# A second fold on GpSimd ahead of a VectorE reduction, in the first attention of a four-layer kernel

## The chip, the cores and the metric

The kernel runs on one core of a Trainium2 chip, as one launch. The metric is device time in microseconds (us), lower is better. The engines are named as the profile names them: PE is TensorE (matmuls), PEld its weight loads, DVE is VectorE, ACT is ScalarE, POOL is GpSimd, SP is the engine that issues the DMAs. Each engine works through its own instructions in order and waits on semaphores for the others.

## The reference, cut to what matters

Four layers follow each other, each with a layer norm ahead of it and one behind it: an attention, a feed-forward part with mixing over time, a second attention, and a mixture of experts. The change is in the first attention alone:

```
Q = einsum('bmd,hdk->bhmk', x, P_q);  K, V likewise       # b=8, m=512, d=128, h=16, k=64
logits = einsum('bhmk,bhnk->bhmn', Q, K) * sqrt(64)
logits = where(causal, logits, -inf)
key_weights = softmax(logits, axis=-1)
o = einsum('bhmm,bhmv->bhmv', key_weights, V)             # only the diagonal of the weights
y = einsum('bhmv,hdv->bmd', o, P_o)
```

The unusual line is the one before the last: of each 512 x 512 matrix of weights only the diagonal is used. So for each token and head the kernel needs three numbers: the maximum of its row of logits, the sum of the row's exponentials, and the exponential that stands on the diagonal. The weight is the third divided by the second.

## The kernel before, in words

The first attention goes through the batch in eight turns, b = 0 to 7. A turn takes the 16 heads as eight pairs c and the 512 tokens as four tiles t of 128, and its unit of work is one pair and one tile: unit u = 4c + t, 32 units in a turn, 256 in the stage. A unit's scores are 128 tokens by 128, 256, 384 or 512 keys (as t is 0, 1, 2 or 3), for both heads of the pair. Turns 0, 1 and 7 are written out, turns 2 to 6 are one loop; all engines walk through the same units.

For each unit the engines hand over in this order:

- PE computes the scores into one of three PSUM buffers (L1428).
- DVE adds the mask, takes the row minimum of the negated sums, and writes them to `probs` in SBUF, one instruction for each head of the pair (L1080). `probs` has four slots, so unit u waits until POOL has read unit u - 4 (semaphore `unit_diag`).
- ACT makes the exponentials in place and sums each row (L766).
- POOL multiplies the diagonal 128 x 128 block of both heads with the identity matrix, so that in each row only the diagonal element is left (`on_diag`, 256 columns, L642), and then adds the right half of each head's 128 columns to the left half, into `diag_parts` (2 x 64 columns, L647). The add waits for the multiplication (`unit_diag`) and, for the slot it writes, for a DVE reduction two pairs back (`diag_ok`).
- Once for each pair DVE sums what is left: the reduction L1068 takes the four units of a pair (4 tiles x 2 heads x 64 columns) to 8 numbers per partition. The reduction for pair c - 1 stands on DVE behind unit 4c + 2; the one for the last pair stands at the turn's end, followed by the reciprocal and the products that make the weights (L1091 to L1098).

Between the units stand steps that a table (`plan`) gives to each unit, among them the projections q, k and v for the next pairs, the spreading of the weights of the batch element before (`vw`, L1039, on DVE, behind a PE matmul), the copies of k on DVE (L1047) and q and v on ACT, and the layer norms. POOL has a part in the norms: `rstds` (L625) raises the variance to the power -1/2. The one for the next turn stands on POOL ahead of unit 19, and DVE needs it for `xn` (L975) behind unit 21; the one for the norm behind an earlier element stands ahead of unit 6 (from turn 2 on). At the beginning of turns 2 to 7 PE multiplies the weighted values of the element two turns back with the output projection (L1379), eight matmuls for the eight pairs, in sixteen instructions.

Behind the last turn POOL has another `rstds`, for the first norm of the next layer, and DVE writes that layer's first `xn`.

## Time and profile before

| what | value |
|---|---|
| runs before | 1589.3 us median of 3 (1582.15 to 1590.95) |
| the profiled execution's own time | 1589.16 us |
| its span in the trace | 1587.4 us |
| busy over the span | PE 89%, DVE 66%, ACT 55%, POOL 35% |
| mean granted PE clock | 0.883 of full speed |

The profiled execution stands within 0.2 us of the median of the runs, and 1.8 us of it lie outside the span. A share of busy time is a mean over four quite different layers; the first attention fills the first third of the span, to about 527 us, and POOL is busy mostly there and in the last layer. A row of the timeline gives start and length in us, engine, line, operation, output and inputs, the shape written and read, how many instructions were merged, and in brackets the engine's idle time before it with what ended it.

### The profile page before, as it was taken

Reading aid. Unit: us, or ns where it says so; the run is one execution under the profiler, and the core shown is the slowest. Engines: PE = TensorE matmul, PEld = TensorE weight load, DVE = VectorE, ACT = ScalarE, POOL = GpSimd, SP = SyncE. Lnnn points to the kernel's source line nnn. Section 1 sums busy time; section 2 is a strip of 40 time slices with the busy share of each in tenths; the row PEclk is TensorE's granted clock in tenths of the full one; section 3 lists DMA queues with packets and bytes.
Section 4 is the critical chain, followed back from the end, with each engine's and each line's share of the span. In section 5 each row is a group of like instructions: output and inputs, shape, how many; then the busy total and the mean of one; then the engine's idle time right before and its main releaser. Section 6 shows DMA issues by size and latency. Waiting matters only on the chain.

```text
span 1587.4 us, 32098 instructions
## 1 busy us (share of the span) xinstructions
PE 1413.1 (89%) x10666; PEld 843.3 (53%) x10666; DVE 1055.4 (66%) x3037; ACT 867.1 (55%) x1995; POOL 563.3 (35%) x738
## 2 busy tenths in 40 slices
PE   5888899898999886898998999999977999999997
PEld 3444444444444454555555555555545777777775
DVE  4877877868778786555646546665426676766765
ACT  4876766867668321354545445454455555455553
POOL 2765755756557341000000000000002455555555
PEclk9899999999999996577768768787788999999999
DMA  7100000000000020000000000000000000000000
GB/s 148 15 12 1 1 1 0 0 0 0 0 0 1 1 70 1 3 3 2 3 2 3 3 3 3 3 4 2 3 2 2 1 7 7 7 4 3 7 7 13
DMA packets 40265, 13.81 MB, mean 9 GB/s; under 512 B 23440, under 2 KB 39836, under 8 KB 40148
## 3 DMA queue, kind: packets, MB, share of 16 engines
q1 hardware_dynamic: 40148, 12.27, 3.4%
q8 instruction: 71, 1.16, 0.3%
q14 instruction: 46, 0.38, 0.1%
HBM read 9.64 MB, written 2.10 MB: 7 GB/s over the span
## 4 chain that ended last, share of the span: by engine, by line
PE 44%; issue 23%; POOL 15%; DVE 13%; ACT 3%; SPq 1%; POOLq 1%; DMA 0%; ACTq 0%; DVEq 0%
POOL act_lo L706 7%; PE proj_ps L1550 7%; POOL on_diag L642 5%; PE proj_ps L1339 5%; PE unit_ps L1593 4%; PE unit_ps L1589 4%; PE proj_ps L1341 3%; PE proj_ps L1340 3%; PE proj_ps L1379 3%; PE unit_ps L1428 2%; DVE negmax L1211 2%; POOL diag_parts L647 2%; PE score_ps L1593 2%; PE score_ps L1589 2%; DVE qa L1175 1%
## 5 line engine op out<-in xcount | busy, mean ns | idle before, releaser
L766 ACT ACTIVATE probs<-probs,negmax 128x128 f32<-128x128 f32 (+3 forms) x512 | 282.3, 554 | 75.7 <-DVE negmax L1080 75.4
L642 POOL TENSOR_TENSOR on_diag<-probs,ident 128x256 f32<-128x256 f32 x256 | 188.9, 738 | 172.9 <-ACT probs L766 170.7
L1211 DVE TENSOR_REDUCE negmax<-unit_ps 128x2 f32<-128x768 f32 (+3 forms) x160 | 132.6, 848 | 143.7 <-PE unit_ps L1593 143.7
L706 POOL TENSOR_TENSOR act_lo<-act_s,act_hi 128x512 fp32r<-128x512 f32 x128 | 164.0, 1289 | 145.3 <-ACT act_hi L911 145.0
L873 ACT ACTIVATE pt<-unit_ps 128x256 f32<-128x256 f32 (+1 forms) x192 | 114.3, 632 | 134.4 <-PE unit_ps L1593 131.9
L1080 DVE CUSTOM_DVE_ANT_0 probs<-unit_ps,mask_row 128x128 f32<-128x128 f32 (+3 forms) x352 | 154.2, 485 | 34.6 <-PE unit_ps L1428 30.1
L1428 PE MATMUL unit_ps<-k_all,q_all 64*128 64x128 f32 (+3 forms) x704 | 140.4, 492 | 19.2 <-DVE k_all L1047 12.7
L625 POOL TENSOR_TENSOR prstd<-pvar,power 128x4 f32<-128x4 f32 x32 | 32.3, 1008 | 322.1 <-DVE pvar L961 322.1
L1292 DVE TENSOR_TENSOR act_f<-silu,unit_ps 128x512 f32<-128x512 f32 x144 | 97.4, 685 | 73.5 <-ACT silu L927 68.7
L1589 PE MATMUL unit_ps<-sub_bf 32*128 32x96 bf16 (+3 forms) x2816 | 116.2, 221 | 33.4 <-DVE qa L1175 26.4
L927 ACT ACTIVATE silu<-unit_ps 128x512 f32<-128x512 f32 x144 | 85.2, 597 | 110.3 <-PE unit_ps L1341 101.9
L625 POOL TENSOR_TENSOR rstd<-var,power 128x4 f32<-128x4 f32 x32 | 32.4, 1013 | 308.1 <-DVE var L961 307.7
L1589 PEld LDWEIGHTS unit_ps<-sub_bf 32*128 32x128 bf16 x2816 | 82.5, 107 | 109.1 <-issue 56.2
L1550 PE MATMUL proj_ps<-pt,va 128*32 128x512 f32 (+3 forms) x1024 | 126.4, 602 | 2.6 <-DVE ao L1186 2.6
L1211 DVE TENSOR_REDUCE negmax<-score_ps 128x2 f32<-128x256 f32 (+2 forms) x96 | 71.8, 776 | 84.6 <-PE score_ps L1593 84.5
L647 POOL TENSOR_TENSOR diag_parts<-on_diag 128x128 f32<-128x128 f32 x256 | 117.4, 459 | 22.9 <-POOL on_diag L642 5.6
L1339 PE MATMUL unit_ps<-xt_hi,e_hi 128*128 128x512 f32 x288 | 116.8, 406 | 1.6 <-DVE wr_lo L1256 1.6
L1339 PE MATMUL proj_ps<-xt_hi,w_hi 128*128 128x512 f32 x192 | 95.8, 499 | 23.1 <-DVE xt_lo L984 12.1
L1340 PE MATMUL unit_ps<-xt_lo,e_hi 128*128 128x512 f32 x288 | 114.2, 397 | 0.0
L1341 PE MATMUL unit_ps<-xt_hi,e_lo 128*128 128x512 f32 x288 | 114.1, 396 | 0.0
L1428 PEld LDWEIGHTS unit_ps<-k_all,q_all 64*128 64x128 f32 x704 | 57.5, 193 | 87.8 <-issue 57.0
L911 ACT CAST act_hi<-act_s 128x512 fp32r<-128x512 f32 x128 | 78.5, 618 | 42.8 <-DVE act_s L1299 40.9
(232 smaller groups left out, 3205.8 us busy)
## 6 DMA issues: line engine op xcount, KB each, us to landing
x<-in_L_attn_x SPq DMA_DIRECT2D x8, 256.0 KB, 4.4
out<-x SPq DMA_DIRECT2D x8, 256.0 KB, 2.3
qa<-negmax_rows SPq DMA_DIRECT2D x64, 8.0 KB
w_raw<-in_L_attn_P_q SPq DMA_DIRECT2D x1, 512.0 KB, 4.5
w_raw<-in_L_attn_P_k SPq DMA_DIRECT2D x1, 512.0 KB, 6.4
w_raw<-in_L_attn_P_v SPq DMA_DIRECT2D x1, 512.0 KB, 7.5
po_raw<-in_L_attn_P_o SPq DMA_DIRECT2D x1, 512.0 KB, 4.3
e_more<-in_L_ffn_Wg SPq DMA_DIRECT2D x4, 128.0 KB, 2.4
```

The costliest lines, as they stand in the source:

```text
L642: nc.gpsimd.tensor_tensor(on_diag[:, u % 2], probs[:, u % NP, :, P * t:P * (t + 1)], ident[:].unsqueeze(1).broadcast_to([P, 2, P]), ALU.mu ...
L647: nc.gpsimd.tensor_tensor(diag_parts[:, c % 2, t], on_diag[:, u % 2, :, 0:P // 2], on_diag[:, u % 2, :, P // 2:P], ALU.add).then_inc(s["di ...
L706: nc.gpsimd.tensor_tensor(act_lo[:, n % NA, i], (act_s if n else act_f)[:, i], act_hi[:, n % NA, i].bitcast(F32), ALU.subtract).then_inc(s ...
L766: nc.scalar.activation(probs[:, u % NP, i, 0:w], probs[:, u % NP, i, 0:w], ACT.Exp, bias=negmax[:, t, 2 * c + i:2 * c + i + 1], scale=-1.0 ...
L1080: v.tensor_tensor_reduce(probs[:, u % NP, i, 0:w], score_units[u % NU][:, i, 0:w], mask_row[:, T - w:T], -1.0, BEYOND, ALU.add, ALU.min, n ...
L1211: v.tensor_reduce(negmax[:, t, GH * g + 2 * pair:GH * g + 2 * pair + 2], fill_ps(2 * (SLOTS * g + u))[:, :, at:at + P * (t + 1)], AX_X, AL ...
L1339: mm(dst, lhs[0], rhs[0], start=start, stop=False, skip_group_check=True)
L1340: mm(dst, lhs[0], rhs[1], start=False, stop=False, skip_group_check=True)
L1341: return mm(dst, lhs[1], rhs[0], start=False, stop=stop, skip_group_check=True)
L1428: ins = mm(score_units[u % NU][:, i, 0:w], q_all[rows, c % 2, P * t:w], k_all[rows, c % 2, 0:w], start=True, stop=True, skip_group_check=True)
L1550: ins = mm(proj_ps[1][SLOT * i:SLOT * (i + 1), P * j:T], va[:, j, GH * g + i], pt[:, g % 2, i, j, P * j:T], start=j == 0, stop=j == NT - 1 ...
L1589: mm(unit[:, i, mask_at + cols.start:mask_at + cols.stop], sub_bf[rows, 0, part], sub_bf[rows, mask, part, cols], start=start and r == 0, ...
```

## The change

`diag_parts` becomes half as wide (32 columns for each tile and head instead of 64). POOL gets one more instruction for each unit: an add, in place, of the right half of `on_diag` onto the left (128 columns, the size of the add that was there), with a semaphore of its own, `diag_fold`. The add into `diag_parts` then waits for it and takes half of what it took, 64 columns. DVE's reduction L1068 reads 256 columns per partition instead of 512; its place and its waits stay.

```
-            diag_parts = sb("diag_parts", [P, 2, NT, 2, P // 2])
+            diag_parts = sb("diag_parts", [P, 2, NT, 2, P // 4])
...
+            "diag_fold": [(0, PAIRS * NT), (0, 0), (0, 0), (0, 0)],
...
                 pool.wait_ge(s["unit_diag"], level("unit_diag", 0, b, u + 1))
+                half = on_diag[:, u % 2, :, 0:P // 2]
+                nc.gpsimd.tensor_tensor(half, half, on_diag[:, u % 2, :, P // 2:P], ALU.add).then_inc(s["diag_fold"], 1)
+                pool.wait_ge(s["diag_fold"], level("diag_fold", 0, b, u + 1))
                 if c >= 2 or not isinstance(b, int) or b > 0:
                     pool.wait_ge(s["diag_ok"], level("diag_ok", 0, b, 0) + (c - 1))
-                nc.gpsimd.tensor_tensor(diag_parts[:, c % 2, t], on_diag[:, u % 2, :, 0:P // 2], on_diag[:, u % 2, :, P // 2:P],
+                nc.gpsimd.tensor_tensor(diag_parts[:, c % 2, t], on_diag[:, u % 2, :, 0:P // 4], on_diag[:, u % 2, :, P // 4:P // 2],
                                         ALU.add).then_inc(s["diag_sum"], 1)
```

The order on PE, DVE, ACT and SP is unchanged. POOL's is longer by one instruction for each unit. In turn 0 this is POOL around the norm for turn 1, which stands ahead of unit 19 (the row `rstd`): first before, units 17 and 18, the norm, unit 19.

```order
L642 TENSOR_TENSOR on_diag<-probs,ident 128x256 [waits diag_sum,unit_exp]
L647 TENSOR_TENSOR diag_parts<-on_diag 128x128 [waits diag_ok,unit_diag]
L642 TENSOR_TENSOR on_diag<-probs,ident 128x256 [waits diag_sum,unit_exp]
L647 TENSOR_TENSOR diag_parts<-on_diag 128x128 [waits diag_ok,unit_diag]
L625 TENSOR_TENSOR rstd<-var,power 128x4 [waits ln_var]
L642 TENSOR_TENSOR on_diag<-probs,ident 128x256 [waits diag_sum,unit_exp]
L647 TENSOR_TENSOR diag_parts<-on_diag 128x128 [waits diag_ok,unit_diag]
```

And the same place on POOL in the changed kernel, unit 18, the norm and unit 19 (its lines are numbered one to four higher, L643 for L642, L651 for L647, L626 for L625; L647 is the new fold there).

```order
L643 TENSOR_TENSOR on_diag<-probs,ident 128x256 [waits diag_sum,unit_exp]
L647 TENSOR_TENSOR on_diag<-on_diag 128x2x64 [waits unit_diag]
L651 TENSOR_TENSOR diag_parts<-on_diag 128x64 [waits diag_ok,diag_fold]
L626 TENSOR_TENSOR rstd<-var,power 128x4 [waits ln_var]
L643 TENSOR_TENSOR on_diag<-probs,ident 128x256 [waits diag_sum,unit_exp]
L647 TENSOR_TENSOR on_diag<-on_diag 128x2x64 [waits unit_diag]
L651 TENSOR_TENSOR diag_parts<-on_diag 128x64 [waits diag_ok,diag_fold]
```

Ahead of the norm stand 19 units with three instructions instead of two. At the end of turn 7 POOL's last rows of the stage are these before: unit 31, the norm of the next layer, and a memset of that layer.

```order
L642 TENSOR_TENSOR on_diag<-probs,ident 128x256 [waits diag_sum,unit_exp]
L647 TENSOR_TENSOR diag_parts<-on_diag 128x128 [waits diag_ok,unit_diag]
L642 TENSOR_TENSOR on_diag<-probs,ident 128x256 [waits diag_sum,unit_exp]
L647 TENSOR_TENSOR diag_parts<-on_diag 128x128 [waits diag_ok,unit_diag]
L625 TENSOR_TENSOR rstd<-var,power 128x4 [waits ln_var]
L664 MEMSET xt_pad 128x2 [waits proj,proj_v]
```

And the same end of POOL's stage in the changed kernel.

```order
L643 TENSOR_TENSOR on_diag<-probs,ident 128x256 [waits diag_sum,unit_exp]
L647 TENSOR_TENSOR on_diag<-on_diag 128x2x64 [waits unit_diag]
L651 TENSOR_TENSOR diag_parts<-on_diag 128x64 [waits diag_ok,diag_fold]
L626 TENSOR_TENSOR rstd<-var,power 128x4 [waits ln_var]
L668 MEMSET xt_pad 128x2 [waits proj,proj_v]
```

What follows the last unit, on POOL and on DVE, stands behind one more POOL instruction of that unit.

## Rows read from the trace of the kernel before

**Rows 1.** Busy time by stretch: stretch, length, PE, PEld, DVE, ACT, POOL, clock, DMA
```profile
240.00:300.00 60.00, 53.52 (x218) 25.43 (x214) 46.45 (x172) 42.33 (x138) 36.65 (x61) 0.97 0.00 0
```

**Rows 2.** Groups by shape, DVE: total busy us, mean ns | idle before
```profile
L1068 DVE TENSOR_REDUCE diag<-diag_parts 128x8 f32<-128x512 f32 x64 | 43.3, 676 | 18.0 <-POOL diag_parts L647 18.0
...
L1274 DVE TENSOR_REDUCE rank<-above 128x32 f32<-128x256 f32 x8 | 3.4, 420 | 0.3
```

**Rows 3.** Groups by shape, POOL
```profile
L642 POOL TENSOR_TENSOR on_diag<-probs,ident 128x256 f32<-128x256 f32 x256 | 188.9, 738 | 172.9 <-ACT probs L766 170.7
L706 POOL TENSOR_TENSOR act_lo<-act_s,act_hi 128x512 fp32r<-128x512 f32 x128 | 164.0, 1289 | 145.3 <-ACT act_hi L911 145.0
L647 POOL TENSOR_TENSOR diag_parts<-on_diag 128x128 f32<-128x128 f32 x256 | 117.4, 459 | 22.9 <-POOL on_diag L642 5.6
...
L682 POOL MEMSET va<- 128x64 f32 x1 | 0.2, 214 | 0.0
```

**Rows 4.** Timeline of POOL in turn 0: units 7, 18 and the norm
```profile
43.41 0.73 POOL L642 TENSOR_TENSOR on_diag<-probs,ident 128x256 f32<-128x256 f32 x1 [1.59 <-ACT probs L766]
44.22 0.46 POOL L647 TENSOR_TENSOR diag_parts<-on_diag 128x128 f32<-128x128 f32 x1
...
57.14 0.73 POOL L642 TENSOR_TENSOR on_diag<-probs,ident 128x256 f32<-128x256 f32 x1
...
58.87 1.02 POOL L625 TENSOR_TENSOR rstd<-var,power 128x4 f32<-128x4 f32 x1 [0.47 <-DVE var L961]
```

**Rows 5.** Timeline of DVE and PE in turn 0, behind that norm
```profile
59.93 2.49 DVE L975 TENSOR_SCALAR xn<-x,mv,rstd 128x128 f32<-128x128 f32 x4
...
64.08 0.80 PE L1428 MATMUL unit_ps<-k_all,q_all 64*128 64x128 f32 x4 [3.20 <-issue]
```

**Rows 6.** Timeline of POOL and DVE in turn 1: unit 3, the norm
```profile
93.03 0.73 POOL L642 TENSOR_TENSOR on_diag<-probs,ident 128x256 f32<-128x256 f32 x1 [2.27 <-ACT probs L766]
...
118.55 1.02 POOL L625 TENSOR_TENSOR rstd<-var,power 128x4 f32<-128x4 f32 x1 [1.33 <-DVE var L961]
...
120.13 1.98 DVE L975 TENSOR_SCALAR xn<-x,mv,rstd 128x128 f32<-128x128 f32 x4
```

**Rows 7.** Timeline of DVE and PE in a looped turn (turn 4)
```profile
290.53 0.42 DVE L1080 CUSTOM_DVE_ANT_0 probs<-unit_ps,mask_row 128x256 f32<-128x256 f32 x1
...
295.55 0.67 DVE L1068 TENSOR_REDUCE diag<-diag_parts 128x8 f32<-128x512 f32 x1
...
298.09 0.50 PE L1339 MATMUL proj_ps<-xt_hi,w_hi 128*128 128x512 f32 x1 [0.20 <-DVE vw L1039]
...
313.46 1.71 DVE L975 TENSOR_SCALAR xn<-x,mv,rstd 128x128 f32<-128x128 f32 x4
```

**Rows 8.** Timeline of POOL in the same turn: unit 3, the norm
```profile
283.85 0.73 POOL L642 TENSOR_TENSOR on_diag<-probs,ident 128x256 f32<-128x256 f32 x1 [1.29 <-ACT probs L766]
...
311.88 1.02 POOL L625 TENSOR_TENSOR rstd<-var,power 128x4 f32<-128x4 f32 x1 [1.25 <-DVE var L961]
```

**Rows 9.** Timeline of POOL, DVE and PE in turn 7: unit 11, the end
```profile
492.92 0.74 POOL L642 TENSOR_TENSOR on_diag<-probs,ident 128x256 f32<-128x256 f32 x1 [2.32 <-ACT probs L766]
...
525.63 0.69 DVE L1068 TENSOR_REDUCE diag<-diag_parts 128x8 f32<-128x512 f32 x1 [1.59 <-POOL diag_parts L647]
...
527.93 1.01 PE L1473 MATMUL unit_ps<-ident,xn 128*128 128x128 f32 x4 [0.62 <-DVE xn L975]
```

**Rows 10.** Timeline of PE at the ends of turns 1 and 4
```profile
135.66 0.47 PE L1339 MATMUL proj_ps<-xt_hi,w_hi 128*128 128x512 f32 x1 [1.78 <-DVE xt_lo L984]
...
138.29 7.13 PE L1379 MATMUL proj_ps<-vw,po_turned 128*128 128x512 f32 x16
...
328.71 0.48 PE L1339 MATMUL proj_ps<-xt_hi,w_hi 128*128 128x512 f32 x1 [1.66 <-DVE xt_lo L984]
...
332.88 0.70 PE L1379 MATMUL proj_ps<-vw,po_turned 128*128 128x512 f32 x1
```

**Rows 11.** PE alone by stretch: stretch, length, busy, granted clock, DMA share, GB/s
```profile
198.00:203.20 5.20, 4.22 (x11) 0.67 0.00 0
```

## The prediction, as it was put on record

> **What bounds the kernel now.** I read the stretch table first, since the change touches only the first attention. In 60 us of its middle PE is busy 53.52 us, DVE 46.45, ACT 42.33 and POOL 36.65 [rows 1]. No engine is full, so the stage is a ring of hand-overs (PE, DVE, ACT, POOL, and back to DVE by the four slots of `probs`), and which engine ends last changes from place to place. The chain of waits leads through POOL as well as through DVE in this stage; that alone does not say that POOL delays anybody, because it also follows POOL through stretches in which DVE's timeline has no gap. So I went through the timelines of DVE and POOL turn by turn and asked at each place where the changed instructions stand which engine had been idle just before. Three kinds of turn come out.
>
> In the looped turns (2 to 6) DVE has no gap around most of its eight reductions: the row at 295.55 has no idle time, and PE's projection at 298.09 waited 0.20 us for the `vw` that stands behind it on DVE [rows 7]. There DVE is on the path, and POOL has gaps (1.29 us ahead of unit 3, 1.25 us ahead of the norm [rows 8]).
>
> In turn 0 the units come faster, since the work for earlier batch elements is not there yet. From unit 7 at 43.41 to unit 18 at 57.14 POOL goes from one unit to the next every 1.25 us [rows 4], as long as its two instructions take: there POOL is already as good as full.
>
> At the end of turn 7 the last reduction waited 1.59 us for POOL, and the next layer's first PE work then waited for `xn` on DVE [rows 9]. There too POOL is what ends last.
>
> **The change part by part.** VectorE's side: 64 reductions of 512 columns at 676 ns become 64 of 256 columns. The trace has a DVE reduction of 256 columns in SBUF, at 420 ns [rows 2], so each saves 0.26 us, 16.4 us in all if each stood on the path (64 x 0.256).
>
> GpSimd's side: the POOL instructions lie nearly on a line, 128 columns 459 ns, 256 columns 738 ns, 512 columns 1289 ns [rows 3], about 2.15 ns per column. The new fold has 128 columns, 0.46 us, and waits for the multiplication as the old add did. That hand-over is 0.08 us, from the end of the multiplication at 43.41 + 0.73 to the add at 44.22 [rows 4]. The last add falls from 128 to 64 columns; no row has that shape. Bounds: not above the 0.459 us of 128 columns, not below the 0.214 us of a POOL memset of 64 columns [rows 3]. The line gives 0.32 us, and I take that, as the three rows it goes through are of the same kind. So a unit costs POOL 0.46 + 0.08 - 0.14 = 0.40 us more. A unit takes 1.24 us back to back (the 1.25 us above hold a few short waits), and 1.64 us after; with the bounds 1.53 and 1.78.
>
> I take the spacing from start to start and not the durations, as rows 4 show that the gap between two dependent POOL instructions is part of the price. The Trainium skill says the same in "Perfetto Trace Analysis", "GPSIMD Engine Instruction": a GpSimd span in a profile is unreliable and should be timed from start to start. By durations alone a unit would come to 1.52 us, and the sum below to about 3 us less.
>
> Turn 0. Twelve units, 7 to 18, from 43.41 on now take 12 x 1.64 = 19.7 us, so POOL reaches the norm at 63.1 instead of 58.87 and ends it at 64.1. DVE's `xn`, which began at 59.93 [rows 5], waits for it: 4.2 us late. On the way DVE's units also wait for free slots of `probs`. Behind `xn` DVE stands without a gap up to the copy of k that PE was waiting for (3.20 us idle ahead of 64.08 [rows 5]), so the 4.2 us pass on to PE. Of the reductions behind it I count one as saved, and the turn's end costs 0.40 - 0.26 = 0.14 us, since PE there waits for the last reduction's product. Turn 0: +4.1 us.
>
> Turn 1. POOL runs nearly without pause from unit 3 at 93.03. Sixteen units to the norm take 26.2 us, so the norm starts at 119.3 instead of 118.55 and ends at 120.3; `xn` had started at 120.13 [rows 6]. What DVE saved before is lost at this point and 0.2 us more; of the reductions behind it two bring 0.45 us together. Turn 1: -0.3 us.
>
> Looped turns. Eight reductions each. The first gains almost nothing: the scores of unit 9, which DVE takes at 290.53 [rows 7], come from PE just then, and PE's work up to there hangs on the copy of k ahead of the reduction. The last two are hidden: the seventh is followed by a wait for PE, and the eighth by sixteen matmul instructions of the output projection, 7.13 us long [rows 10]. Of the other five, two are capped by PE itself, which waited only 0.20 us [rows 7]. I take 1.05 us of the 5 x 0.26 = 1.3 us. Is POOL still covered? From unit 3 at 283.85 sixteen units at 1.64 us and one more norm on the way (1.02 us) make 27.3 us: the second norm could start at 311.1 and end at 312.1, and DVE, 0.66 us ahead by then, wants it at 313.46 - 0.66 = 312.8 [rows 7, 8]. Covered by 0.7 us. The cover is gone at 1.68 us per unit, and `xn` is later than it was before at 1.72. Five turns: -5.2 us.
>
> Turn 7. No norm for a next turn breaks the row, and POOL is full from unit 11 at 492.92 [rows 9]. Twenty-one units at 1.64 us make 34.4 us; with DVE 0.3 us ahead at the start they end at 527.0 against 525.6. The reduction gives 0.26 us back, so the next layer starts 1.1 us late: +1.1 us.
>
> Behind that the next layers run as before, shifted. Sum: +4.1 - 0.3 - 5.2 + 1.1 = -0.3 us on the profiled execution's 1589.2 us, which is 0.1 us from the median of the runs. I predict 1589 us: a gain in five turns that is given back in turns 0 and 7.
>
> With the lower bound (1.53 us per unit) turn 0 costs 2.8 us, turn 1 gains 1.0, the loop 5.2, and turn 7 costs 0.4: 1586 us. With the upper bound (1.78 us) turn 0 costs 5.8 us, turn 1 2.0, each looped turn 0.5 (2.5 together), and turn 7 4.4: 1604 us.
>
> **The rivals.** *POOL becomes the bound everywhere.* Its place is the norm ahead of unit 19, its price is 16 x 0.01 us per turn for each 0.01 us that a unit takes longer, and it decides from 1.72 us per unit on. For it speaks that the short add may have a floor; that POOL's multiplication and DVE's `xn` already disturb each other (2.49 us for four `xn` in turn 0 against 1.71 in turn 4 [rows 5, 7]); and that POOL then meets DVE in more of its time. Against it: the three POOL shapes lie on a line. At the upper bound 1604 us, half way 1596 us. The Trainium skill has a rule that speaks for it: "GPSIMD Engine Reference", "Performance versus the Vector engine", puts elementwise work on GpSimd at about half VectorE's speed. Here that is 1.6 us of POOL for four units against 0.26 us of DVE for their pair; by the rule the change would lose, by the rows it loses only where POOL ends last.
>
> *VectorE's saving is off the path.* DVE's 0.26 us may each time run into a PE or ACT wait that I did not see. Then the loop gains nothing, and what is left is turn 0 (4.4 us), turn 1 (0.2 us) and turn 7 (1.4 us): 1595 us. Against it stands the gapless DVE of rows 7.
>
> *The clock changes sides.* At the ends of turns 2 to 6 PE falls to half its clock (granted 0.67 of full speed in the stretch of turn 2's end [rows 11], the lower level of 1.2 GHz in part of it), after it had waited for `xt_lo`; at the end of turn 1 it waited as long and did not fall. The same seven groups of matmuls take 332.88 - 328.71 = 4.17 us in turn 4 and 138.29 - 135.66 = 2.63 us in turn 1 [rows 10], a price of 1.54 us. Should the shifted hand-overs avoid all five, 7.7 us go: 1581 us. For it: the wait is about the same in both cases, so little decides. Against it: the same shift may bring the fall to another wait.
>
> **How the numbers follow.** My forecast, gains and losses that nearly cancel, 0.52; POOL the bound, 0.20; the saving off the path, 0.15; the clock, 0.13. The forecast's own range is 1585 to 1594. The range that should hold 8 times in 10 reaches to the clock's 1581 with a little beyond it, and past the half-way point of the slow rival: 1580 to 1600. Half a per cent, 8 us, is about what can be told from no change here (the three runs before lie 8.8 us apart). Faster than 1581: half of the clock rival and a tail of the forecast, 0.15. Slower than 1597: most of POOL's rival and tails of the others, 0.24. Within: 0.61.
>
> **What would show it.** Right: POOL's starts in turn 0 from unit 7 to 18 about 1.64 us apart, and `xn` of turn 0 near 64 us; the reduction at 0.42 us; looped turns shorter by about 1 us; the last reduction of turn 7 waiting about 1 us longer for POOL. Wrong: a spacing under 1.5 or over 1.7 us; a looped turn as long as before or longer, with DVE waiting for `rstd` or POOL's multiplication; or a change of the granted clock at the turns' ends.

## The result, and the profile after

| kernel | median, us | runs | ratio to the kernel before | 95% interval |
|---|---|---|---|---|
| before | 1589.3 | 5 | | |
| changed | 1601.4 | 5 | 1.0075 | 1.0042 to 1.0107 |
| changed, again (e5) | 1601.0 | 12 | 1.0027 | 0.9989 to 1.0065 |
| changed, a third time (e12) | 1599.6 | 10 | 1.0053 | 1.0019 to 1.0088 |

The changed kernel is slower: its medians lie 10 to 12 us above those of the kernel before (1589.3 to 1590.6 beside them), though the interval of e5's ratio takes in no change at all. The prediction said 1589, with 1580 to 1600. The ratios, here and below, leave out executions more than 1.5% above a kernel's fastest, while the medians hold all of them (in e1, e9, e10 and e12 one each of 1714 to 4262 us), and that is why e5's ratio looks milder than its median. The profiled execution of the changed kernel took 1596.1 us, 6.9 us more than the profiled one of before.

The groups of the changed instructions in it (line, engine, operation, shapes, count; busy us, mean ns; idle time ahead and its releaser) answer to rows 2 and 3:

```profile
L643 POOL TENSOR_TENSOR on_diag<-probs,ident 128x256 f32<-128x256 f32 x256 | 186.8, 730 | 80.5 <-ACT probs L770 80.0
L647 POOL TENSOR_TENSOR on_diag<-on_diag 128x128 f32<-128x128 f32 x256 | 116.9, 457 | 20.1
L651 POOL TENSOR_TENSOR diag_parts<-on_diag 128x64 f32<-128x64 f32 x256 | 84.7, 331 | 22.9 <-POOL on_diag L647 5.6
L1072 DVE TENSOR_REDUCE diag<-diag_parts 128x8 f32<-128x256 f32 x64 | 26.2, 410 | 24.4 <-POOL diag_parts L651 24.4
```

The reduction saves 0.27 us each time (676 to 410 ns); the short add costs 0.33 us, where 0.32 was estimated. Turn 0 in the timelines of POOL, DVE and PE, against rows 4 and 5:

```profile
43.45 0.73 POOL L643 TENSOR_TENSOR on_diag<-probs,ident 128x256 f32<-128x256 f32 x1 [1.18 <-ACT probs L770]
44.25 0.46 POOL L647 TENSOR_TENSOR on_diag<-on_diag 128x128 f32<-128x128 f32 x1
44.79 0.32 POOL L651 TENSOR_TENSOR diag_parts<-on_diag 128x64 f32<-128x64 f32 x1
45.07 0.73 POOL L643 TENSOR_TENSOR on_diag<-probs,ident 128x256 f32<-128x256 f32 x1
...
62.90 1.02 POOL L626 TENSOR_TENSOR rstd<-var,power 128x4 f32<-128x4 f32 x1
...
63.96 2.35 DVE L979 TENSOR_SCALAR xn<-x,mv,rstd 128x128 f32<-128x128 f32 x4 [1.67 <-POOL rstd L626]
...
67.97 0.80 PE L1432 MATMUL unit_ps<-k_all,q_all 64*128 64x128 f32 x4 [4.75 <-issue]
```

From 43.45 to 45.07 a unit takes POOL 1.62 us, and the row of twelve ends at 62.90, four us later than before. `xn` comes 4.0 us late and PE's scores 3.9 us late. So far everything is as predicted.

Then the ends of turns 1 and 6 (start of the output projection), the last reduction, and the first two groups of transposes of the feed-forward layer. Rows 9 and 10 answer to it; in the kernel before, turn 6 ends at 462.62 and the second transposes start at 543.00:

```profile
141.84 1.55 PE L1383 MATMUL proj_ps<-vw,po_turned 128*128 128x512 f32 x3
...
459.05 2.41 PE L1383 MATMUL proj_ps<-vw,po_turned 128*128 128x512 f32 x5
...
523.28 0.42 DVE L1072 TENSOR_REDUCE diag<-diag_parts 128x8 f32<-128x256 f32 x1 [3.43 <-POOL diag_parts L651]
...
525.31 1.00 PE L1477 MATMUL unit_ps<-ident,xn 128*128 128x128 f32 x4 [2.19 <-DVE xn L979]
...
549.15 1.06 PE L1477 MATMUL unit_ps<-ident,xn 128*128 128x128 f32 x4
```

Turn 1 ends 3.55 us late (141.84 against 138.29). The five looped turns bring 7.12 us back (317.21 us against 324.33), turn 7 costs 0.95, and PE starts the next layer at 525.31 instead of 527.93, **2.6 us early**. Between the first and the second transposes lie 23.84 us instead of 15.07, and there the gain turns into a loss of 6.2 us. The rest of the kernel takes 1045.2 us against 1044.4. Sum: 3.55 - 7.12 + 0.95 + 8.77 + 0.8 = 6.95 us.

Where the 8.8 us are is read from the busy time by stretch (stretch, length, busy us and instructions of PE, PEld, DVE, ACT and POOL, granted clock, DMA share, GB/s), first before, then changed:

```profile
528.00:543.00 15.00, 13.37 (x36) 5.15 (x37) 13.03 (x51) 1.53 (x3) 2.01 (x2) 1.00 0.00 1
```

```profile
528.00:543.00 15.00, 14.48 (x18) 4.09 (x17) 8.47 (x33) 0.05 (x1) 2.01 (x2) 0.50 0.00 0
543.00:550.00 7.00, 7.00 (x11) 2.88 (x12) 3.69 (x16) 0.58 (x1) 0.00 (x0) 0.50 0.00 1
```

PE does half as many instructions in the same 15 us, at a granted clock of 0.50, the lower of its two levels (1.2 GHz). Ahead of it PE had been idle for 2.19 us, where the kernel before has 0.62 [rows 9]: counted from the end of turn 6, PE is done with its own work 0.6 us earlier, and the first transposes come 0.95 us later, behind a later POOL.

### The profile page after: what moved, and what is told of

Its sections match the earlier page's. It is cut to its first block, busy times and chain, and to the rows that moved or that the text cites. A ratio compares the mean times of both kernels' runs of the same rounds, so it can differ in the third digit from the quotient of the medians.

```text
span 1594.3 us, 32354 instructions
## 1 busy us (share of the span) xinstructions
PE 1420.0 (89%) x10666; PEld 844.5 (53%) x10666; DVE 1043.9 (65%) x3037; ACT 867.3 (54%) x1995; POOL 641.0 (40%) x994
## 4 chain that ended last, share of the span: by engine, by line
PE 47%; issue 17%; POOL 16%; DVE 15%; ACT 4%; SPq 1%; POOLq 1%; DMA 0%; ACTq 0%; DVEq 0%
POOL act_lo L710 7%; PE proj_ps L1554 7%; PE proj_ps L1343 5%; POOL on_diag L643 4%; PE unit_ps L1597 4%; PE unit_ps L1593 4%; PE proj_ps L1383 4%; PE proj_ps L1345 3%; PE proj_ps L1344 3%; POOL on_diag L647 3%; PE unit_ps L1432 3%; DVE probs L1084 2%; DVE negmax L1215 2%; PE score_ps L1597 2%; ACT probs L770 2%
## 5 line engine op out<-in xcount | busy, mean ns | idle before, releaser
L643 POOL TENSOR_TENSOR on_diag<-probs,ident 128x256 f32<-128x256 f32 x256 | 186.8, 730 | 80.5 <-ACT probs L770 80.0
L626 POOL TENSOR_TENSOR prstd<-pvar,power 128x4 f32<-128x4 f32 x32 | 32.3, 1008 | 317.9 <-DVE pvar L965 317.9
L626 POOL TENSOR_TENSOR rstd<-var,power 128x4 f32<-128x4 f32 x32 | 32.9, 1027 | 307.2 <-DVE var L965 306.8
L1593 PE MATMUL unit_ps<-sub_bf 32*128 32x128 bf16 (+3 forms) x2816 | 116.1, 222 | 33.6 <-DVE qa L1179 26.8
L647 POOL TENSOR_TENSOR on_diag<-on_diag 128x128 f32<-128x128 f32 x256 | 116.9, 457 | 20.1
```

Source lines behind the costliest of these rows:

```text
L643: nc.gpsimd.tensor_tensor(on_diag[:, u % 2], probs[:, u % NP, :, P * t:P * (t + 1)], ident[:].unsqueeze(1).broadcast_to([P, 2, P]), ALU.mu ...
L647: nc.gpsimd.tensor_tensor(half, half, on_diag[:, u % 2, :, P // 2:P], ALU.add).then_inc(s["diag_fold"], 1)
L1593: mm(unit[:, i, mask_at + cols.start:mask_at + cols.stop], sub_bf[rows, 0, part], sub_bf[rows, mask, part, cols], start=start and r == 0, ...
```

## The experiments

The theory after the first comparison: PE's wait at the hand-over to the feed-forward layer, grown from 0.62 to 2.2 us, drops the clock, and that is the loss. Rivals: the longer POOL code or one of its waits delays the layer, or the fall is chance. In the diffs, `...` leaves out lines, changed ones among them. What `two` selects holds for POOL's second fold and, where nothing else is said, for the width of VectorE's reduction.

**e1, PE filled at the hand-over** (changed kernel):

```
+            for n in range(4):
+                mm(turn_bank(0)[:], po_turned[:, n], vw[:, n], start=True, stop=True, skip_group_check=True)
             ffn_turn(0)
```

> The changed kernel, with four more matmul instructions of 128x512 on PE (their product is overwritten and used by nothing) between the last output projection of turn 6 and the first transposes of the feed-forward layer, where the changed kernel's PE stood idle for 2.19 us. Theory, the idle PE: the idle time made PE fall to half its clock, and the layer's first 24 us at that clock cost 9.2 us. Then no row of the stretch from 526 to 550 us shows a granted clock of 0.5, the first matmul on xt_pad starts near 541 us instead of 550.0, and the kernel takes about 9 us less than the changed one: 1587 in the trace, a ratio of 0.998 to 1.002 to the kernel before. Rival, a wait or the longer POOL code delays the layer: PE's filling changes nothing, 1596 in the trace, 1.007. Rival, chance of where the hand-over falls: the clock falls anyway, at this place or the next, and no more than 3 us are won.

Measured: 1595.8 us, 1.0041 (1.0010 to 1.0073), 4 to 6 us under the changed kernel where 9 were expected. First to second transposes took 14.66 us, with no half clock. But the first transposes came only at 529.84: a call of 512 columns is two matmul instructions, so the filling was about 3.5 us long in a wait of 2.2, and turn 6 took 66.42 us in this profile instead of 63.93, with a longer half-clock stretch at the same place. The fall left the hand-over, and the total shows little of it.

**e2, turn 7 folded once** (changed kernel):

```
+                two = not isinstance(b, int) or b < B - 1
+                if two:
                     half = on_diag[:, u % 2, :, 0:P // 2]
...
+                w = P // 4 if two else P // 2
```

> The changed kernel, with turn 7 folded once as in the kernel before (reduction of 512 columns there), turns 0 to 6 folded twice. Theory, the idle PE: POOL ends turn 7 no later than before, PE waits about 0.6 us ahead of the next layer and keeps its full clock; the loop's gain of 3.6 us at the end of turn 6 stands to the end: 1585.6 in the trace, a ratio of 0.998. Rival, the longer POOL code of the loop delays the layer: the loss stays, 1596. Rival, chance of where the hand-over falls: either of the two, with PE's idle time telling nothing of it.

Measured: 1595.8 us, 1.0044 (1.0009 to 1.0079). PE waited 0.63 us, and 15.06 us lie between the transposes, as the theory has it. Turn 6 was 2.4 us longer than in the changed kernel's profile, and turn 7 was 3.1 us longer up to its last output projection, with more of both at half clock. The time expected was missed by 10 us: the hand-over is not the only place.

**e3, second fold in turns 1 to 6** (meant). As it ran, POOL did fold twice in turns 1 to 6, but VectorE's turns are written out one by one, so the condition on `b` held for turn 1 alone there; in turns 2 to 6 the reductions read 512 columns, half of them stale. Its output is therefore not the reference's; its turns 2 to 6 show POOL's cost without VectorE's saving:

```
+                two = not isinstance(b, int) or b == 1
...
-                    v.tensor_reduce(diag[:, :, 2 * c:2 * c + 2], diag_parts[:, c % 2], AX_X, ALU.add).then_inc(s["diag_ok"], 1)
+                    w = P // 4 if not isinstance(b, int) or b == 1 else P // 2
+                    v.tensor_reduce(diag[:, :, 2 * c:2 * c + 2], diag_parts[:, c % 2, :, :, 0:w], AX_X, ALU.add).then_inc(s["diag_ok"], 1)
```

> The second fold in turns 1 to 6 only; turns 0 and 7 folded once as before. Theory: turn 0 no longer pays its 4.1 us for a full POOL, turn 1 pays its -0.3, the loop gains the 7.1 us that the changed kernel's trace shows between the ends of turns 1 and 6, and PE keeps its clock at the end of turn 7 as in the kernel before: 1589.2 - 7.4 = 1582 in the trace, a ratio of 0.995. Rival, the loop's gain is one of clock and place and goes when everything stands 3.5 us earlier: 1584 to 1589, with half-clock stretches back at the ends of the looped turns.

Measured: 1593.7 us, 1.0054 (1.0030 to 1.0078). The ends of turns 2 and 3:

```profile
201.30 1.98 PE L1387 MATMUL proj_ps<-vw,po_turned 128*128 128x512 f32 x4
...
266.14 2.41 PE L1387 MATMUL proj_ps<-vw,po_turned 128*128 128x512 f32 x5
```

A looped turn takes 64.84 us, as before (64.87), but that does not show that POOL's second fold is free there: the clock falls in mid-turn here and at the turn's end in the kernel before. The kernel of e4 below folds once in all turns, and in its turn 3 the clock falls at the same place as here (granted 0.66 from 230 to 235 us in both profiles). That turn, from 201.33 to 265.96, takes 64.63 us, 0.21 us less. The difference stands in DVE's four `xn`, which take 1.89 us here and 1.72 us there. Turn 1 ends at 136.48.

**e4, the kernel before with a late POOL at the end of turn 7:**

```
+                if isinstance(b, int) and b == B - 1 and u == UNITS - 1:
+                    for n in range(3):
+                        nc.gpsimd.tensor_tensor(delay_s[:, n], ident[:].unsqueeze(1).broadcast_to([P, 2, P]),
+                                                ident[:].unsqueeze(1).broadcast_to([P, 2, P]), ALU.mult)
```

> The kernel before, with one thing more: in turn 7 POOL makes three multiplications of 128x256 that nothing uses, 2.2 us, ahead of the last unit's. Theory, the idle PE: PE's idle time ahead of the feed-forward layer grows from 0.62 to about 2.8 us, PE falls to half its clock there, and the kernel takes 2.2 + 9 us more: 1600 in the trace, a ratio of 1.007. Rival, the loss belongs to the changed POOL code or its waits and not to the idle time: 2.2 us more and no half clock from 528 to 550 us, 1591.4, 1.0014.

Here `delay_s` is a buffer of its own. Measured: 1597.1 us, 1.0069 (1.0047 to 1.0092). The end of turn 3 and the same two groups of transposes:

```profile
265.96 2.41 PE L1384 MATMUL proj_ps<-vw,po_turned 128*128 128x512 f32 x5
...
527.23 1.15 PE L1478 MATMUL unit_ps<-ident,xn 128*128 128x128 f32 x4 [2.34 <-DVE xn L980]
...
551.66 0.69 PE L1478 MATMUL unit_ps<-ident,xn 128*128 128x128 f32 x4
```

The wait is 2.34 us, the distance 24.43 us. So the kernel before can be given the changed kernel's loss at the hand-over by a late POOL alone, without a second fold. The longer POOL code as the cause of that loss is out.

**e5, the changed kernel again:**

> The changed kernel, unedited, run beside the next three on the same chip. In e1 to e3 the half-clock stretches of turns 6 and 7 were longer than in the changed kernel's first profile, though PE did the same work there after the same wait (1.69 us for the copy of k ahead of unit 12). Theory, the idle PE: the fall at the hand-over to the feed-forward layer is there in every execution, so the median stays 8 to 12 us above the kernel before, 1.005 to 1.008. Rival, chance: the first five runs were unlucky, and the median comes down to 1592 or less, 1.002.

Measured: 1601.0 us over 12 runs, but the profile (1596.6 us) is another one:

```profile
535.23 1.01 PE L1477 MATMUL unit_ps<-ident,xn 128*128 128x128 f32 x4 [2.25 <-DVE xn L979]
...
550.30 0.60 PE L1477 MATMUL unit_ps<-ident,xn 128*128 128x128 f32 x4
```

PE waited 2.25 us and its clock did **not** fall. The theory in its strict form is wrong. This execution had lost its time already: the hand-over comes 10 us later than in the first profile. One of the stretches, turn 4:

```profile
270.00:335.00 65.00, 60.54 (x236) 29.51 (x236) 48.94 (x186) 45.04 (x145) 48.66 (x96) 0.92 0.00 0
```

Its turns took 65.36, 62.83, 66.37, 65.37 and 62.83 us; from 100 us to the hand-over some 34 us were at half clock against 10 to 12 us in the first profile (what the granted clock of each turn's stretch lacks to 1.00, doubled, times the stretch). The same work, behind the same wait of 1.7 us for the copy of k, fell for longer. Over the 12 runs the mean granted clock goes with the time: 0.890 at 1582.1 us, 0.881 at 1593.5, 0.875 at 1604.0, 0.871 at 1610.6. Runs of before that were granted 0.881 to 0.882 took 1589.5 to 1593.4 us. So the kernels are a few us apart at equal clock, and the changed one is mostly granted less.

**e6, second fold in turns 1 to 6, for both engines** (e3 with VectorE's condition `0 < b < B - 1`):

> The second fold in turns 1 to 6 with VectorE's reductions of these turns at 256 columns (in e3 those of turns 2 to 6 had still read 512), turns 0 and 7 as in the kernel before. Theory: looped turns of 62.7 us without a fall of the clock and 63.9 with a short one, against 64.84 in e3 without VectorE's saving; no fall at the hand-over to the feed-forward layer, since PE waits 0.6 us there; 1582 if the falls inside turns 6 and 7 are short, 1588 if they are as long as in e2: ratio 0.995 to 0.999. Rival, the place of the hand-overs in time decides alone: the median stays at e2's 1.004 or above.

Measured: 1590.0 us, 0.9983 (0.9951 to 1.0015): even with the kernel before. PE waits 0.62 us at the hand-over, at 521.16, and the layer takes 15.07 us to the second transposes.

**e7 and e8, PE filled inside the turns as well.** e7 is e6 with the lines below, e8 the kernel before with them:

```
+            def keep_busy(b, u):
+                pe.wait_ge(s["unit_max"], level("unit_max", 0, b, 2 * (u - NU + 1)))
+                for n in range(3):
+                    mm(score_units[u % NU][:, 0], po_turned[:, 0], po_turned[:, 0:4].rearrange("p c d -> p (c d)"),
+                       start=True, stop=True, skip_group_check=True)
...
+                    if c == 3 and scored(b) and not (isinstance(b, int) and b == 0):
+                        keep_busy(b, NT * c)
...
+                            if step == "q" and off == 1 and not (isinstance(b, int) and b == 0):
+                                keep_busy(b, u + 1)
```

> e6 with PE kept at work in the two waits of each of turns 1 to 7 ahead of which the clock fell in one kernel or the other: three matmul instructions of 128x512 (about 1.3 us, product unused) ahead of unit 12, where PE waits 1.7 us for the copy of k, and three ahead of the next turn's q, where it waits 1.5 us for xt_lo. Theory, the idle PE: no half clock between 100 and 526 us, looped turns of 62.7 us all five, turn 7 at 57 us, and 1589 - 5 x 2.1 - 0.5 = 1578 us, ratio 0.993. Rival, the clock does not follow PE's idle time: half-clock stretches stay or move, and the filling costs what it delays; 1585 to 1592.

> The kernel before with the same filling of PE as e7 and no second fold. Theory, the idle PE: the falls at the ends of turns 2 to 6 go, at 1.54 us each, so looped turns of 63.3 us and 1589.2 - 7.7 = 1581.5 us, ratio 0.995; then e7's further gain, about 3 us, is what the second fold is worth where the clock does not enter. Rival: the turns stay at 64.9 us, 1589.

Measured: e7 1594.5 us, 1.0010 (0.9980 to 1.0040); e8 1599.9 us, 1.0058 (1.0031 to 1.0085). Both missed. The clock did what was expected, but the filling was too long. e7 from 100 to 520 us, and its filling in turn 6:

```profile
100.00:520.00 420.00, 404.11 (x1626) 193.13 (x1625) 323.12 (x1214) 304.74 (x977) 319.40 (x620) 1.00 0.00 1
```

```profile
421.48 2.84 PE L1405 MATMUL unit_ps<-po_turned 128*128 128x512 f32 x6
424.25 0.49 PE L1444 MATMUL unit_ps<-k_all,q_all 64*128 64x128 f32 x4
```

Three calls are six instructions, 2.84 us, in a wait of 1.7 us. A looped turn took 64.4 us (e7) and 64.9 us (e8), at full clock all the way.

**e9, e10 and e11, filling of the right length:** `po_turned[:, 0:2]` (256 columns, 1.4 us) in place of `[:, 0:4]`. e9 is the kernel before with it, e11 is e6 with it. e10 is the changed kernel with it and with e1's lines for two calls instead of four.

> e8 with a filling of the right length. In e8's sister e7 three calls of 512 columns were six matmul instructions, 2.84 us, in waits of 1.7 and 1.5 us, and so delayed each turn; now three calls of 256 columns, about 1.4 us. Kernel before, no second fold. Theory, the idle PE: no half clock from 100 to 526 us, looped turns of 63.3 us (64.87 less the 1.54 us of the fall at each turn's end), the next layer's first transposes near 520 instead of 527.9. Rival: turns stay at 64.9, then the fall at the end cost nothing.

> The changed kernel with the same short filling, and two calls of 512 columns (1.8 us) in the 2.2 us wait ahead of the feed-forward layer. Theory: no half clock from 100 to 550 us, looped turns of 62.7 us all five, first transposes of the next layer near 521.5, and the median 8 us or more under that of e12. Rival, what the changed kernel loses is POOL's or a wait's: median as e12's.

> e6 (second fold in turns 1 to 6 only) with the short filling. Theory: turn 1's end at 136 to 138, five turns of 62.7, first transposes of the next layer near 515, and 1575 to 1580 us if the later layers take the 1059 to 1066 us that they took in the other profiles. Rival: the later layers lose to the clock what the first attention gains; 1585.

Measured: e9 1585.0 us, 0.9973 (0.9944 to 1.0003); e10 1595.0 us, 1.0020 (0.9992 to 1.0048); e11 1582.9 us, 0.9942 (0.9915 to 0.9969). e10 lies 4.6 us under e12, where 8 or more were expected, and e11 came out between its theory and its rival. e9 and e10 in their profiles: the clock ahead of 100 us and behind it, one group of `xn` on DVE, the ends of turns 1 and 6, the first and the second transposes, e9 first:

```profile
20.00:100.00 80.00, 67.54 (x289) 35.88 (x289) 57.13 (x218) 61.43 (x195) 48.75 (x83) 0.94 0.22 41
100.00:500.00 400.00, 376.80 (x1572) 186.36 (x1570) 320.76 (x1169) 291.79 (x938) 252.33 (x419) 1.00 0.00 1
```

```profile
138.70 1.55 PE L1379 MATMUL proj_ps<-vw,po_turned 128*128 128x512 f32 x3
...
310.79 1.71 DVE L975 TENSOR_SCALAR xn<-x,mv,rstd 128x128 f32<-128x128 f32 x4
...
455.30 1.98 PE L1379 MATMUL proj_ps<-vw,po_turned 128*128 128x512 f32 x4
...
520.64 1.01 PE L1483 MATMUL unit_ps<-ident,xn 128*128 128x128 f32 x4 [0.62 <-DVE xn L975]
...
535.71 0.60 PE L1483 MATMUL unit_ps<-ident,xn 128*128 128x128 f32 x4
```

```profile
20.00:100.00 80.00, 64.75 (x267) 33.20 (x267) 51.55 (x202) 56.43 (x179) 55.54 (x112) 0.87 0.22 40
100.00:500.00 400.00, 380.68 (x1592) 188.90 (x1592) 314.98 (x1183) 295.85 (x951) 318.69 (x632) 1.00 0.00 1
```

```profile
142.79 1.55 PE L1383 MATMUL proj_ps<-vw,po_turned 128*128 128x512 f32 x3
...
313.11 2.11 DVE L979 TENSOR_SCALAR xn<-x,mv,rstd 128x128 f32<-128x128 f32 x4
...
456.51 1.98 PE L1383 MATMUL proj_ps<-vw,po_turned 128*128 128x512 f32 x4
...
522.66 1.10 PE L1487 MATMUL unit_ps<-ident,xn 128*128 128x128 f32 x4 [0.40 <-DVE xn L979]
...
537.81 0.60 PE L1487 MATMUL unit_ps<-ident,xn 128*128 128x128 f32 x4
```

From the end of turn 1 on this is the change without the clock. Five looped turns: 313.72 against 316.60 us, 0.58 us gained in each. Turn 7: 66.15 against 65.34 us, 0.8 us lost. The 142.79 - 138.70 = 4.1 us lost in turns 0 and 1 are not the change alone, since e10 was granted less clock there (0.87 against 0.94 from 20 to 100 us); e16 to e18 below set that right. The gain of a looped turn is smaller than VectorE's saving because its four `xn` take 2.11 us beside POOL's three instructions a unit and 1.71 us beside two. And a looped turn of the kernel before takes 63.32 us instead of 64.87 where its clock does not fall at the turn's end: 1.55 us, the price that the prediction gave.

e11's profile, of an execution of 1592.2 us, shows that the clock can fall in the same stretch without a long wait. The two groups of transposes, and the granted clock between them:

```profile
517.84 1.01 PE L1491 MATMUL unit_ps<-ident,xn 128*128 128x128 f32 x4 [0.64 <-DVE xn L982]
...
540.02 0.67 PE L1491 MATMUL unit_ps<-ident,xn 128*128 128x128 f32 x4
```

```profile
518.00:523.00 5.00, 3.97 (x18) 2.05 (x17) 4.82 (x23) 1.54 (x3) 0.00 (x0) 1.00 0.00 0
523.00:540.00 17.00, 17.00 (x20) 5.15 (x20) 9.73 (x38) 0.00 (x0) 2.02 (x2) 0.50 0.01 1
```

This is another fall than that of the changed kernel: the clock stays up for 5 us behind the first transposes and falls behind two further waits of PE, 0.33 us for ACT at 520.04 and 0.71 us for DVE at 521.48. It costs 7.1 us.

**e12, the changed kernel a third time:**

> The changed kernel, unedited, beside e9 to e11 on the same chip. Its first two profiles lost their time at different places (24 us of half clock behind the first attention in one; longer half-clock stretches in turns 0 to 5 in the other). Theory, the half clock falls at changing places and its sum is what is lost: the median is again 1595 to 1602, 5 to 12 us above the kernel before, with stretches at half clock between 60 and 560 us adding up to more than before's. Rival, chance alone: within 3 us of before.

Measured: 1599.6 us, 1.0053 (1.0019 to 1.0088). The profile (1603.4 us) is like the first up to the hand-over (turn 1's end at 142.35, the loop 317.5 us); it waits 2.27 us there and takes 24.16 us to the second transposes, and the layers behind take 6 us more.

**e13, turn 0 alone folded once; e14, only the hand-over filled; e15, e11 with the hand-over filled too.** e13 is e2 with `two = not isinstance(b, int) or b > 0`. e14 is e1 with two calls instead of four. e15 is e11 with one call of 256 columns there.

> The changed kernel with turn 0 alone folded once as before; turns 1 to 7 twice. Medians so far: 1600 with both (e5, e12), 1595.8 without turn 7's second fold (e2), 1590.0 without either (e6). If turn 0's full POOL is worth its 4.1 us and turn 7's hand-over the rest, independently of each other: turn 1's end at 136 to 138, PE's wait ahead of the feed-forward layer 2.2 us, and a median of 1594 to 1596, 1.003 to 1.004. If the hand-over's fall of the clock makes up the loss: 1598 or more. If turn 0 does: 1591 or less.

> The changed kernel, with 1.8 us of unused matmuls (two calls of 128x512) in PE's wait of 2.2 us ahead of the feed-forward layer, and nothing else. Theory, the fall at the hand-over follows from that wait: first to second transposes of that layer 15.1 us apart and not 24, and the median falls from 1600 to about 1593 (8.8 us in some two of three executions). Rival, the fall comes anyway, behind the shorter waits that follow: 24 us apart, or 1598 to 1601.

> e11 (second fold in turns 1 to 6, short filling of turns 1 to 7) with one call of 128x256, 0.45 us, in the 0.64 us wait ahead of the feed-forward layer as well. If the wait of 0.64 us and those behind it decide that layer's clock: 15.1 us from its first to its second transposes, median 1581 or less, ratio 0.993. If not: as e11, 1583, with the fall there in some executions.

Measured: e13 1596.1 us, 1.0053 (1.0019 to 1.0087). Counted from the median of the kernel before that ran beside each, the change costs 10 to 12 us with both turns folded twice, 7.3 with turn 7 taken out (e2), 8.1 with turn 0 taken out, and nothing with both taken out (e6, -0.6). Taking out one turn alone brings 2 to 5 us, taking out both 10 or more; with intervals of some 5 us to either side these runs do not settle how the two shares add up. e13's profile waits 2.26 us at the hand-over and takes 24.05 us.

e14: 1593.6 us, 1.0027 (1.0001 to 1.0052), as the theory had it, 6 to 8 us under the changed kernel. Its profile, however, is that of an execution of 1602.3 us, and there the rival, a fall behind the shorter waits that follow, was right:

```profile
529.20 1.88 PE L1500 MATMUL unit_ps<-vw,po_turned 128*128 128x512 f32 x4
531.47 1.10 PE L1477 MATMUL unit_ps<-ident,xn 128*128 128x128 f32 x4 [0.39 <-DVE xn L979]
...
553.76 0.60 PE L1477 MATMUL unit_ps<-ident,xn 128*128 128x128 f32 x4
```

22.29 us in spite of the filling. The granted clock is 1.00 from 531.5 to 536.5 us and 0.50 from 536.6 to 553.6: as in e11, it falls behind PE's waits of 0.32 and 0.71 us inside the layer, not behind the one that was filled.

e15: 1580.9 us, 0.9946 (0.9920 to 0.9972), its twelve runs between 1576.1 and 1587.0. It beats the kernel before, and its median lies some 19 us under those of the changed one; how much of that is the fold and how much the filling was not separated (the filling alone, e9, is at 0.9973).

```profile
513.90 0.59 PE L1514 MATMUL unit_ps<-vw,po_turned 128*128 128x256 f32 x2
514.60 1.10 PE L1491 MATMUL unit_ps<-ident,xn 128*128 128x128 f32 x4
...
529.76 0.60 PE L1491 MATMUL unit_ps<-ident,xn 128*128 128x128 f32 x4
```

**e16 to e18, single profiles: e10 twice more, then e9 once more:**

> e10 once more, for its profile. If the hand-over still falls in some executions: 22 to 24 us between the first and the second transposes of the feed-forward layer, instead of 15.1, and 1592 or more. If the later layers lose it: 15.1 us there, and 1050 us or more from the second transposes to the end, instead of 1046.3.

> As e16. In both theories no half clock from 100 to 520 us, the end of turn 1 at 142 to 143 us and looped turns of 62.7 us.

> e9 once more, for its profile: the end of turn 1 near 138.7 us, looped turns of 63.3 us, 15.1 us at the hand-over behind a wait of 0.62 us, and 1043 to 1048 us behind it; 1579 to 1586 in all.

Measured: 1579.3, 1577.4 and 1586.5 us, beside one run of the kernel before at 1579.3 us; the layers behind the hand-over were some 5 us shorter in all three than in most other profiles. e16 and e17 show no half clock from 100 us to the second transposes, 15.2 us at the hand-over, and looped turns of 62.8 us. e18 has turns of 63.3 us and the hand-over of the kernel before. The end of turn 1 and the hand-over, e18 and then e16:

```profile
140.31 7.13 PE L1379 MATMUL proj_ps<-vw,po_turned 128*128 128x512 f32 x16
...
522.28 1.01 PE L1483 MATMUL unit_ps<-ident,xn 128*128 128x128 f32 x4 [0.62 <-DVE xn L975]
...
544.43 0.71 PE L1483 MATMUL unit_ps<-ident,xn 128*128 128x128 f32 x4
```

```profile
142.81 7.13 PE L1383 MATMUL proj_ps<-vw,po_turned 128*128 128x512 f32 x16
...
522.77 1.09 PE L1487 MATMUL unit_ps<-ident,xn 128*128 128x128 f32 x4 [0.43 <-DVE xn L979]
```

From e18's first to its second transposes lie 22.15 us: the clock fell, 5 us behind the transposes as in e11. Ahead of 100 us e16 and e18 were granted the same clock (0.87 from 20 to 100 us), so this pair is the change without the clock from end to end: 2.5 us lost in turns 0 and 1, 2.9 gained in the loop, 0.9 lost in turn 7, in all **0.5 us lost**. e17 against e9, both at 0.94 there, gives 2.65 - 2.53 + 0.94 = **1.1 us lost**. None of the three was an execution near e10's median, so where that loses 10 us against e9's was not seen.

All twenty profiles together, by PE's wait ahead of the first transposes, and by when the clock fell behind them (in brackets the distance to the second transposes):

| wait | profiles | fell at once (23.8 to 24.4 us) | fell 5 us later (22.2 to 22.3 us) | did not (14.7 to 15.2 us) |
|---|---|---|---|---|
| 2.2 to 2.3 us | changed, e4, e5, e12, e13 | 4 | 0 | 1 (e5) |
| 0.62 to 0.64 us | before, e2, e3, e6 to e9, e11, e18 | 0 | 2 (e11, e18) | 7 |
| filled, under 0.5 us left | e1, e10, e14 to e17 | 0 | 1 (e14) | 5 |

At once is within 1.5 us of the first transposes. This fall goes with the long wait: 4 of 5 profiles against 0 of 15. The later fall comes behind short waits inside the layer, in 3 of the other 15. At 9.0 us in 4 of 5 against 7.1 us in 2 of 9, the long wait is worth an estimated 5.6 us in the mean; e2 against the changed kernel (2 to 6 us) and e14 (6 to 8 us) agree in size. The counts are small.

## Why the prediction was wrong, step by step

**The durations were right.** Reduction 0.27 us saved against 0.26 predicted; POOL's unit 1.62 us against 1.64; the short add 0.33 against 0.32. Start to start was the measure to take: the durations of the three POOL instructions add up to 0.73 + 0.46 + 0.32 = 1.51 us. The Trainium skill's "Perfetto Trace Analysis", "GPSIMD Engine Instruction", asks for that, and the row agrees.

**Turns 0 and 1 were right in kind.** `xn` of turn 0 at 63.96, where it was said to be near 64. The end of turn 1 was put 3.8 us late (4.1 - 0.3): it was 3.55 in the first pair of profiles, and 2.5 to 2.65 in the filled kernels at equal clock.

**Turn 7 was right.** +1.1 predicted, 0.95 and 0.8 measured; the last reduction waits 3.43 us for POOL instead of 1.59. What stood in that row besides was not read on: the wait does not stop at DVE, it is PE's wait too.

**The looped turns were mis-sized.** 1.05 us a turn was 0.5 to 0.58 us where the clock stays up, so the term is -2.5 to -2.9 us and not -5.2. POOL's second fold was put at nothing there as long as the norm stays covered. It is not free: DVE's four `xn`, from 1.71 us, take 2.11 us beside it (e9, e10). The prediction had named this disturbance for POOL's rival and gave it no price in the loop. VectorE's saving itself was about right: e3's 64.84 us without it against 63.9 us in the changed kernel's turns with a short fall in mid-turn, 0.9 us. The profile's -7.1 and e5's -1.6 are the gain mixed with the clock: the changed kernel loses the falls at its turns' ends and gets others behind its 1.7 us wait in mid-turn, short in the first profile and long in e5's.

**The sum without the clock** is +0.5 to +1.1 us (e16 against e18, e17 against e9), near the predicted -0.3. Part of that is luck, as a gain of the loop put 2.3 to 2.7 us too high meets a loss of turns 0 and 1 put about 1.3 us too high.

**The step that failed is "Behind that the next layers run as before, shifted".** The layer behind did not run as before: at half clock its first stretch took 8.8 us longer in the first profile, and 8.8 to 9.4 us longer in four of the five profiles with the longer wait. The prediction had the clock as its third rival, but only at the ends of the looped turns and only as a gain (1581 us); that a shift may bring the fall to another wait it said without a place or a price. The price of one fall at a turn's end was right (1.55 us), the sign and the place were wrong. It named the 1.1 us by which POOL would end later and did not ask who idles meanwhile. A fall at the hand-over costs more than five at the turns' ends together (5 x 1.55 = 7.8 us), as it lasts longer: the clock stood at 0.50 for the whole 22 us from 528 to 550 us, against some 3.4 us at the end of turn 2 (0.33 of 5.2 us, doubled [rows 11]).

**The range** (1580 to 1600) did not hold 1601.4. POOL's rival, which came nearest in time (1604, half way 1596), would have come out there for a wrong reason: at 1.62 us per unit POOL never became the bound in the looped turns.

**What stays open.** Why the clock falls behind a wait in one execution and not in the next: e5 waited 2.25 us and kept its clock. Of the 10 us in the medians the hand-over explains an estimated 5 to 6 and the change without the clock about 1; the rest is not shown. e2 has no long wait at the hand-over and still costs 7 us. And the medians of e9 and e10 lie 10 us apart with the turns' waits filled in both, of which the profiles at equal clock explain about 1; the rest is in executions that were not profiled.

## What to carry to other kernels

Follow a later hand-over to the engine that waits at its end, and ask what TensorE does in that wait and what dense work stands behind it: 1.6 us more of idle time took 8.8 us with it in most profiles here. Put the extra work of such a trade only where its engine has gaps (turns 1 to 6 here; in e6 the loss is gone, though no gain is clear of the noise). Measure it by an experiment that does one engine's half alone, and compare turns whose clock fell at the same place: a gap on POOL did not make its work free, as DVE's `xn` grew beside it. Before sizing a gain from the rows of one execution, look whether its clock fell there, since 1.55 of this kernel's 64.87 us per turn were that; a filling of unused matmuls shows the time without it, and must be shorter than the wait it fills.

## What the runs showed of the hardware

- The granted clock fell to its lower level behind single waits of PE of 1.66 us (before, the looped turns' ends), 1.69 us (changed, mid-turn) and 2.19 to 2.34 us (the hand-over), and did not fall behind others of the same length (1.78 us at the end of turn 1 before, 1.69 us in the changed kernel's turn 2, 2.25 us in e5). The Trainium skill, "TensorE: Matmul & The Clock Gate", "A second HAM failure mode: psum-queue depth-cycling", describes a kernel in which short idle times between groups of matmuls were enough to make the clock change to and fro; these traces agree, with a fall in e11 behind waits of 0.64, 0.33 and 0.71 us.
- The four `xn` of a looped turn take VectorE 1.71 us beside two GpSimd instructions a unit and 2.11 us beside three (e9, e10; both at full clock).
- One kernel's executions differ by 28 us (1582.1 to 1610.6 in e5), and the mean granted clock orders them nearly without exception.
- Unused matmuls in PE's waits kept the clock at 1.00 for 400 us (e9, e10). One call of 128x512 in f32 is two matmul instructions, about 0.9 us.
